# Attention and routed experts on one core: weighted sums for two quads at a time, with three buffers of probabilities

**Trace summary.** How to read it: one execution, slowest core, us unless ns; L and a number is a source line. 1 busy time by engine, 2 the same in 40 slices (tenths; PEclk the granted TensorE clock), 3 DMA queues, 4 the chain that set the end, 5 groups by cost and what they waited for, 6 DMA issues and landing times.

```text
span 670.7 us, 12312 instructions
## 1 busy us (share of the span) xinstructions
PE 578.8 (86%) x4158; PEld 285.3 (43%) x4158; DVE 480.8 (72%) x1094; ACT 377.7 (56%) x852; POOL 163.5 (24%) x250
## 2 busy tenths in 40 slices
PE   5697799999899999999999998999999505999940
PEld 3344344434344343343333342333332305999940
DVE  6768689888989788989988888889600262555525
ACT  2205547666567656676767665677799322444413
POOL 6613701010350100430000000700000033555545
PEclk9859899999999999999999998999999856999985
DMA  6502322110120101020100000000000012222233
GB/s 174 169 22 73 98 82 66 38 51 16 37 83 21 33 6 47 6 80 2 51 2 20 0 2 1 30 6 0 1 2 1 1 47 55 66 64 67 61 109 103
DMA packets 35209, 30.08 MB, mean 45 GB/s; under 512 B 4370, under 2 KB 32988, under 8 KB 35148
## 3 DMA queue, kind: packets, MB, share of 16 engines
q1 hardware_dynamic: 30336, 22.86, 11.8%
q0 software_dynamic: 2272, 4.72, 2.1%
q10 hardware_dynamic: 2540, 1.72, 0.8%
HBM read 12.80 MB, written 6.85 MB: 29 GB/s over the span
## 4 chain that ended last, share of the span: by engine, by line
PE 53%; DVE 15%; issue 15%; POOL 8%; DMA 4%; SPq 2%; ACT 1%; POOLq 0%; ACTq 0%; DVEq 0%
PE bank L1201 15%; PE scoresT L1186 13%; PE bank L1125 11%; DVE mpart L882 9%; POOL expert_rows L652 6%; PE scoresT L1125 5%; PE scoresT L1089 2%; PE scoresT L1188 1%; PE bank L1127 1%; DMA xres<-in_L_attn_x 1%; POOL probs L645 1%; PE bank L1103 1%; POOL routed_rows L602 1%; DVE stats L896 1%; PE bank L1153 1%
## 5 line engine op out<-in xcount | busy, mean ns | idle before, releaser
L740 ACT ACTIVATE probs<-scoresT 128x512 f32<-128x512 f32 (+3 forms) x640 | 297.8, 541 | 130.6 <-PE scoresT L1186 67.8
L882 DVE TENSOR_REDUCE mpart<-bank 128x1 f32<-128x512 f32 (+3 forms) x432 | 248.7, 604 | 33.7 <-PE bank L1127 16.5
L1186 PE MATMUL scoresT<-QA,KA 110*128 110x512 bf16 (+3 forms) x640 | 215.1, 351 | 1.9 <-DMA QA<-mT 1.2
L1125 PE MATMUL bank<-KA,QA 107*128 107x512 bf16 (+3 forms) x432 | 153.7, 360 | 12.0 <-DVE mpart L882 6.7
L1201 PE MATMUL bank<-probs,vaug 128*9 128x512 f32 (+3 forms) x1280 | 147.7, 534 | 0.1
L882 DVE TENSOR_REDUCE mpart<-scoresT 128x1 f32<-128x512 f32 (+1 forms) x208 | 125.7, 604 | 16.2 <-PE scoresT L1127 9.3
L1186 PEld LDWEIGHTS scoresT<-QA,KA 110*128 110x128 bf16 x640 | 62.0, 98 | 96.0 <-ACT probs L740 58.4
L1125 PE MATMUL scoresT<-KA,QA 107*128 107x512 bf16 (+1 forms) x208 | 73.7, 354 | 5.1 <-DVE mpart L882 4.8
L1125 PEld LDWEIGHTS bank<-KA,QA 107*128 107x128 bf16 x432 | 42.7, 99 | 76.6 <-DVE mpart L882 53.2
L580 POOL CAST msplit<-negm 128x16 bf16<-128x16 f32 x16 | 3.1, 196 | 272.7 <-DVE negm L889 272.7
L1263 PE MATMUL scoresT<-probs,late_use 128*128 128x128 f32 (+1 forms) x468 | 63.7, 278 | 0.4 <-ACT probs L789 0.4
(11 more groups left out here) (149 smaller groups left out, 489.3 us busy)
## 6 DMA issues: line engine op xcount, KB each, us to landing
KA<-late_use SPq DMA_DIRECT2D x27, 128.0 KB
QA<-pro SPq DMA_DIRECT2D x108, 32.0 KB
pro<-in_L_ffn_w SPq DMA_DIRECT2D x16, 176.0 KB, 2.4
probs<-routed_rows SPq DMA_DIRECT2D x39, 66.0 KB
pro<-const_cos_sin SPq DMA_DIRECT2D x8, 256.0 KB
pro<-expert_rows SPq DMA_DIRECT2D x4, 512.0 KB, 5.5
QA<-pro SPq DMA_DIRECT2D x18, 64.0 KB
xres<-in_L_attn_x SPq DMA_DIRECT2D x4, 256.0 KB, 7.2
```

Of the source, the lines that this page charges most:

```text
L740: nc.scalar.activation(probs[:, t % 2, hh, q0:QT], st[:, st_bank(m), q0:QT], ACT.Exp, scale=SCALE).then_inc(exp_done, 1)
L882: V.tensor_reduce(mpart[:, n % 4, c, bb * G + hh:bb * G + hh + 1], max_bank(k)[:, 0:w], X, ALU.max).then_inc(max_read, 1)
L1125: last = M.matmul(dst[:, 0:w], QA[0:SPAN, h, bb * P:(bb + 1) * P], KA[0:SPAN, h, c * QT:c * QT + w], start=True, stop=True)
L1186: last = M.matmul(dst[:, q0:QT], KA[0:ROWS, h, bass.ts(kb, P)], QA[0:ROWS, h, q0:QT], start=True, stop=True)
```

**Timings so far.**

- time, median of 3 runs: 672.12 us (670.38 to 674.59)
- time of the profiled execution: 672.58 us
- its span in the profile: 670.7 us
- TensorE matmuls busy: 578.8 us, 86%
- VectorE busy: 480.8 us, 72%
- ScalarE busy: 377.7 us, 56%
- GpSimd busy: 163.5 us, 24%
- exponentials, 640: 297.8 us, mean 541 ns
- sums over keys, 1280 matmuls: 147.7 us, mean 534 ns
- scores, 640 matmuls: 215.1 us, mean 351 ns

**Task.**

```python
q = rope(heads(x @ W_q.T + b_q)); k = rope(heads(x @ W_k.T + b_k)); v = heads(x @ W_v.T + b_v)
probs = softmax((q @ k.T + causal_mask) / sqrt(8), axis=-1)
x = layernorm(x + (probs @ v).reshape(b, t, d) @ W_o.T + b_o)
scores = softmax(x @ gate_w.T)
_, sel = top_k(scores + expert_bias, 2)
# rows sorted by expert, each scaled by its score
routed_out[e] = (silu(xe @ w1[e]) * (xe @ w3[e])) @ w2[e]
out = layernorm(x + sum of the two routed_out rows of each token)
```

**Patch.** The sums run only in even iterations, for the two quads before. Probabilities get a third buffer, which costs 8 KB in each partition. The room comes from three places: the padding rows are kept once and not twice, written to the spare rows first and renumbered by GpSimd in iteration 17 before they are written behind each expert's rows; z2 has one buffer; attnT moves to where z2's second buffer was, so that its first copy waits for the loads of the last keys from that memory.

```diff
+BUFFERS = 3
+PADS_AT = 17
...
-        probs = sb("probs", [P, 2, G, QT])
+        probs = sb("probs", [P, BUFFERS, G, QT])
...
-        attnT = sb("attnT", [P, BPT, P])
...
-        z2 = late_use[:, BPT * P:3 * BPT * P].rearrange("p (s b d) -> p s b d", s=2, b=BPT)
+        z2 = late_use[:, BPT * P:2 * BPT * P].rearrange("p (b d) -> p b d", b=BPT)
+        attnT = late_use[:, 2 * BPT * P:3 * BPT * P].rearrange("p (b q) -> p b q", b=BPT)
...
-        padrow = sb("padrow", [P, 2 * E, W])
+        padrow = sb("padrow", [P, E, W])
...
             sp.wait_ge(pad_first_ready, 1)
+            sp.wait_ge(pads_numbered, 1)
...
-                link(nc.gpsimd.iota(padrow[:, :, D:D + 1].bitcast(I32), pattern=[[P, 2 * E], [0, 1]], base=T * TOPK, channel_multiplier=1))
+                link(nc.gpsimd.iota(padrow[:, :, D:D + 1].bitcast(I32), pattern=[[P, E], [0, 1]], base=T * TOPK + E * P, channel_multiplier=1))
...
+                if t == PADS_AT:
+                    pool.wait_ge(spares_written, 16)
+                    nc.gpsimd.iota(padrow[:, :, D:D + 1].bitcast(I32), pattern=[[P, E], [0, 1]], base=T * TOPK, channel_multiplier=1).then_inc(pads_numbered, 1)
...
-                    if t >= 2:
-                        act.wait_ge(pv_done, t - 1)
+                    if t >= BUFFERS:
+                        act.wait_ge(pv_done, t - BUFFERS + 1)
...
-                        nc.scalar.activation(probs[:, t % 2, hh, q0:QT], st[:, st_bank(m), q0:QT], ACT.Exp, scale=SCALE).then_inc(exp_done, 1)
+                        nc.scalar.activation(probs[:, t % BUFFERS, hh, q0:QT], st[:, st_bank(m), q0:QT], ACT.Exp, scale=SCALE).then_inc(exp_done, 1)
...
-                        nc.scalar.activation(attnT[:], side[:].rearrange("p (b q) -> p b q", b=BPT), ACT.Copy).then_inc(side_read, 1)
+                        if i == 0:
+                            for k in (TILES - 2, TILES - 1):
+                                act.wait_ge(k_loaded[k], 16 * LOADS)
+                        nc.scalar.activation(attnT, side[:].rearrange("p (b q) -> p b q", b=BPT), ACT.Copy).then_inc(side_read, 1)
...
-                if 1 <= t <= QUADS:
+                if t % 2 == 0 and 2 <= t <= QUADS:
+                    weigh(t - 2)
                     weigh(t - 1)
```

More of the change, by code:

```diff
@@ L354, in build @@
         dve_const = sem("dve_const")
+        pads_numbered = sem("pads_numbered")
         spares_written, pads_written = sem("spares_written"), sem("pads_written")
@@ L752, in _ @@
                     act.wait_ge(pool_const, 2)
-                    act.dma_start(xs_dram[E * CAP:XS_ROWS, :].rearrange("(e p) w -> p e w", p=P), padrow[:, E:2 * E, :]).then_inc(spares_written, 16)
+                    act.dma_start(xs_dram[E * CAP:XS_ROWS, :].rearrange("(e p) w -> p e w", p=P), padrow[:]).then_inc(spares_written, 16)
                 if t == LAST_TILE_AT:
@@ L920, in job @@
                     xi = xres[:, i * BPT:(i + 1) * BPT, :]
-                    V.tensor_tensor(z2[:, i % 2], side[:].rearrange("p (b d) -> p b d", b=BPT), xi, ALU.add).then_inc(side_read, 1)
+                    V.tensor_tensor(z2, side[:].rearrange("p (b d) -> p b d", b=BPT), xi, ALU.add).then_inc(side_read, 1)
                 if kind == "stats":
                     dve.wait_ge(side_read, JOB_NO["proj", i] + 1)
-                    moments(i, z2[:, i % 2])
+                    moments(i, z2)
                 if kind == "norm":
@@ L927, in job @@
                     for b in range(BPT):
-                        last = V.tensor_scalar(xres[:, i * BPT + b, :], z2[:, i % 2, b, :], mv[:, i, b, 0:1], rstd[:, i, b:b + 1], ALU.subtract, ALU.mult)
+                        last = V.tensor_scalar(xres[:, i * BPT + b, :], z2[:, b, :], mv[:, i, b, 0:1], rstd[:, i, b:b + 1], ALU.subtract, ALU.mult)
                     last.then_inc(x1_done, 1)
@@ L1200, in weigh @@
                 for hh in range(G):
-                    last = M.matmul(acc[hh * 32:hh * 32 + C + 1, q0:QT], vaug[:, kb, hh * GROUPS + RESIDUES[g], :], probs[:, t % 2, hh, q0:QT],
+                    last = M.matmul(acc[hh * 32:hh * 32 + C + 1, q0:QT], vaug[:, kb, hh * GROUPS + RESIDUES[g], :], probs[:, t % BUFFERS, hh, q0:QT],
                                     start=kb == 0, stop=kb == quads_of(n) - 1, skip_group_check=True)
```

**Outcome.** The edit cost 4.4% of the run time.

The changed kernel takes 701.47 us (median of 6 runs, 696.99 to 704.5), the kernel before beside it 671.16 us (670.14 to 674.59). The ratio is 1.0435, 95% interval 1.0402 to 1.0468: 4.4% slower. The profiled spans are 701.9 and 670.7 us.

The account below looks back on a forecast made before the run. The prediction took TensorE to bound the attention stretch. Saved switches of 17.6 us less 8 us of new waits for VectorE gave a gain of about 9.5 us: 662.5 us, range 654 to 672.

Parts of the forecast that it names:

- The saving of 17.6 us: Attention: pairing two quads' sums makes 80 switches between scores and sums instead of 160, saving 80 x 0.22 = 17.6 us.
- the way out: Switch from a block of sums to the next scores: 0.98 us less 0.85 for eight matmuls, about 0.13 us.
- one way in: Switch from the last mask matmul to the sums: start at 331.61 instead of after 0.06 us, about 0.10 us.
- TensorE sets the time in the attention: Attention stretch: TensorE busy 126.15 of 130 us, so its time per quad and new waits act on the total.
- New waits for VectorE at 0.1 us per pair, 8 us in all: Blocks of two sums: TensorE waits for VectorE's row maxima in three banks, giving back 8 us of the saving.
- The strongest way to the other side: Attention pairs: VectorE needs 4.9 us and idles 0.9, so 5.8 us not 5.6; about 682 us; slower by over 1%: 0.12.
- ScalarE has slack, and the third buffer keeps it from waiting: Attention: ScalarE, busy 86.84 of 130 us, has slack, and the third buffer spares it waiting for the later sums.
- The renumbering, the single z2 and the moved attnT off the path: Memory part of the change: GpSimd's renumbering, one z2 buffer and the moved attnT were claimed to cost 0.

**Why the prediction was wrong.**

The main cause of the 30 us is that the sums of two quads, placed together, starve the two engines that read TensorE's other results, and TensorE then waits for them to give PSUM banks back. The larger part is VectorE, which reduces the row maxima. Between quads 16 and 140 it stood still for 76.6 us and not 50.7, and the stretch grew from 374.3 to 396.6 us. When the reductions read only half of their columns, that same stretch was 7.4 us shorter with the new order than with the old (354.1 against 361.5 us), and the totals could not be told apart (653.24 against 654.64 us). With full reductions and two maximum tasks put between the two blocks of sums the stretch took 386.4 us: 10.2 of its 22.3 us came back with the broken block (at most 6.9 of them by TensorE's clock, which fell for 13.7 us in the changed kernel and not in this one), and the other 12.1 us, which have to do with bunching the sums of two quads at all, were not taken apart. The smaller part is ScalarE in the last 20 quads, 44.4 against 37.7 us, and 37.0 against 36.5 us with exponentials of half the columns.

Point by point:

- **The saving of 17.6 us** (80 switches between scores and sums, 0.22 us each) was right as a mechanism and near in size on TensorE itself. A block of sixteen takes 1.84 us where two of eight take 1.96, so 0.12 us against the 0.13 forecast for the way out, and one way in, forecast at 0.10 us, is gone. With reductions of half the columns, where VectorE hardly holds TensorE up, TensorE's busy time was 11.6 us shorter in the new order over the 62 pairs of quads 16 to 140, of 62 x 0.22 = 13.6. The Trainium skill, "TensorEngine Tiling (Array Packing)", Key Properties, says that changing the tiling mode drains TensorE; by that rule a switch costs time whatever is computed. The trace agrees in that a way in and a way out cost about 0.22 us together; whether it is a drain that takes them, no run shows. What reached the time, with reductions halved, was 7.4 us, as TensorE was also idle for 4.2 us more.
- **TensorE sets the time in the attention**, read from 126.15 us busy of 130: true only in the main. When the reductions of the old order read half of their columns, with every matmul as it was, quads 16 to 140 went from 374.3 to 361.5 us. So 12.8 us of the old time already hung on VectorE, and there was no free room in which a longer gap could hide. The busy share did not show it, since a matmul of 512 columns counts as busy for 0.39 us when the next one is held up, and takes 0.22 us of the engine when it is not.
- **New waits for VectorE at 0.1 us per pair, 8 us in all**: this is the step that failed. Over those 62 pairs the stretch grew by 22.3 us although 13.6 us of switches were saved by the estimate, so the waits and what follows from them, the clock included, cost about 35.9 us, 0.58 us per pair. The forecast set a block of 1.85 us against a stock of three maxima, 1.7 us. Two things were left out. VectorE does not enter with a full stock: over the 62 blocks it had a median of 1.25 us of work left. And its dead time does not end with the block: the next scores come first, then a maximum, and it starts a median of 0.54 us after the block. The forecast also took a pair of quads for 5.6 us with 4.9 us of work for VectorE; over the 62 pairs it was 6.0 us with 5.2 us of work. The 0.8 us between them are no reserve, as the 12.8 us above show. The idle times of 0.80 and 0.81 us that it read behind single blocks were long ones: from the start of a block to the first reduction behind it the median was 0.23 us before and 1.06 us after. The Trainium skill, "Perfetto Trace Analysis", Matmuls, advises to rotate independent groups of matmuls through different PSUM banks, so that reading one out overlaps the next. Here they do rotate, and the trace shows how far three banks reach: VectorE was idle for 0.82 us per pair with two blocks of 0.98 us, and for 1.24 us with one of 1.84 us.
- **The strongest way to the other side**, a pair that takes 5.8 us and not 5.6 because VectorE stands still for 0.9 us in it, named this mechanism, with 682 us. It was undersized: VectorE stood still for 1.24 us per pair, and a pair took 6.40 us and not 6.04, 0.36 us more and not 0.2. Its own 0.2 us would make 12 us over 62 pairs or 16 over 80, where 682 us allows for 10. It had only 0.12 of the chances together with all other ways to be slower.
- **ScalarE has slack, and the third buffer keeps it from waiting**: true where maxima run, false in the last 20 quads. There ScalarE was busy for 35.87 of 37.7 us in the kernel before, which the average of the window from 190 to 320 us (86.84 of 130) hid. The buffer of probabilities was never short; the banks of scores were. Halving the exponentials took 7.4 us off these quads in the changed kernel and 1.2 us in the kernel before.
- **The renumbering, the single z2 and the moved attnT off the path**: right. With them alone, and the sums of one quad in each iteration, the kernel took 672.01 us against 672.37.
- **What was not thought of**: TensorE's clock. Between quads 16 and 140 of the changed kernel three windows hold falls to its lower level: 172 to 180 us at 0.57 of full speed, 390 to 395 at 0.66 and 425 to 429.5 at 0.62. At half speed within them that is 6.9, 3.4 and 3.4 us at the lower level, 13.7 in all; the kernel before had one fall, 400 to 415 us at 0.89, or 3.3 us. The 10.4 us more are worth at most half of that, 5.2 us of the 22.3, as an estimate that takes work at half speed to last twice as long; where TensorE waited anyway they are worth less. After the last sums, where the path runs through small operations and then the experts, the changed kernel needs 149.0 us and not 146.0, and the clock was 0.53 in its first 43.3 us against 0.61 in the first 39.0 before. With reductions of half the columns the clock was 1.00 in the stretch of both orders, and both needed 146.4 us after the last sums, so those 3.0 us do not come from the new order as such. From 7.4 us faster with those reductions to 22.3 us slower with full ones is a swing of 29.7 us, far more than 5.2 us of clock. No run isolated the clock; its share is a reading of windows, not a cause shown.

**What to carry to other kernels.**

Take the work that one engine does in a block without results for the others, and add the time until the first new result behind it. Hold the sum against the stock that the others really have when the block begins, not against the number of banks times the cost of one. Before you call one engine the limit by its busy share, make the work of the second one cheaper in an experiment: here the second, at 88%, already cost 12.8 us. And look at each stretch by itself: in the one with no maxima ScalarE was at its limit, 95% busy, where it was 67% busy in the stretch from which its slack was read.

**What the runs showed of the hardware.**

Within a block of sums in column groups, a second set of eight matmuls of 512 columns adds 0.86 us (1.84 less 0.98), while a block of eight costs 0.98 us and about 0.10 us ahead of it (the sums start 0.15 us after the last mask matmul, where the next matmul otherwise starts after 0.06). So 0.22 us go to entering and leaving.

The granted clock fell at short waits. Between quads 16 and 140 each of the four falls, three in the changed kernel and one in the kernel before, came at a wait of TensorE for VectorE of 1.38 to 1.54 us. Such a wait did not always bring one: with two maximum tasks between the sums TensorE waited 1.54 us at the same place of the program, and the clock stayed at 1.00. In the changed kernel the wait of 1.54 us stands ahead of the second of these rows, and the matmul of 512 columns behind it took 0.63 us and not 0.39. The window from 172 to 180 us shows a granted clock of 0.57, nearly the level of 1.2 GHz throughout, and the one behind it the full 2.4 GHz:

```profile
170.87 0.39 PE L1135 MATMUL bank<-KA,QA 107*128 107x512 bf16 x1 [0.21 <-DVE mpart L892]
...
173.24 0.19 PE L1174 MATMUL bank<-r_mask,tri 128*128 128x32 bf16 x1 [1.54 <-DVE attn L922]
...
173.84 0.63 PE L1135 MATMUL bank<-KA,QA 107*128 107x512 bf16 x1
```

```profile
172.00:180.00 8.00, 6.76 (x32) 1.84 (x33) 4.15 (x11) 2.39 (x4) 0.00 (x0) 0.57 0.17 54
180.00:190.00 10.00, 8.65 (x55) 3.06 (x51) 8.20 (x21) 5.60 (x11) 3.96 (x7) 1.00 0.00 1
```
